# Weighting the gathered rows of four steps in one VectorE operation

**Profile.** How to read it: one execution, slowest core, us unless ns; L and a number is a source line. 1 busy time by engine, 2 the same in 40 slices (tenths; PEclk the granted TensorE clock), 3 DMA queues, 4 the chain that set the end, 5 groups by cost and what they waited for, 6 DMA issues and landing times. The chain is left out here.

```text
span 10089.6 us, 117858 instructions
## 1 busy us (share of the span) xinstructions
PE 6442.9 (64%) x24404; PEld 4283.4 (42%) x24405; DVE 5634.3 (56%) x10631; ACT 2319.2 (23%) x5562; POOL 5750.7 (57%) x6179
## 2 busy tenths in 40 slices
PE   1899915655135555837777467774688883956563
PEld 0455503433033343625555245553466661434442
DVE  7222205555667776566666756667466666044446
ACT  0111100000000000025555255553333332400001
POOL 0766657777027776007777167774277770067772
PEclk6999957777567876967777777777899996976666
DMA  0333325555113333035555255554244441333331
GB/s 12 115 119 124 124 72 157 156 156 151 45 61 103 103 103 115 17 97 160 153 153 153 69 148 153 153 153 124 68 126 126 126 121 51 146 109 103 103 102 60
DMA packets 627059, 1131.84 MB, mean 112 GB/s; under 512 B 256224, under 2 KB 364741, under 8 KB 607345
## 3 DMA queue, kind: packets, MB, share of 16 engines
q0 software_dynamic: 264640, 663.10, 23.7%
q1 hardware_dynamic: 348049, 456.05, 14.0%
q10 hardware_dynamic: 14112, 9.64, 0.4%
HBM read 926.77 MB, written 201.52 MB: 112 GB/s over the span
## 5 line engine op out<-in xcount | busy, mean ns | idle before, releaser
L1651 POOL DMA_INDIRECT ga_got<-h_table,src_at x1664 | 1689.3, 1015 | 1253.3 <-POOLq L1526 507.8
L1107 PE MATMUL ag_sum<-ag_got,ag_hot 128*128 128x257 f32 (+1 forms) x3328 | 1257.9, 543 | 893.2 <-DVE acc L1148 437.9
L1107 PEld LDWEIGHTS ag_sum<-ag_got,ag_hot 128*128 128x128 f32 x3328 | 858.9, 270 | 1292.4 <-DVE acc L1148 683.8
L1080 POOL DMA_INDIRECT ag_got<-kr_table,ag_at x832 | 809.2, 973 | 791.0 <-ACT ag_at L1091 537.9
L1080 POOL DMA_INDIRECT ag_got<-vr_table,ag_at x832 | 808.8, 972 | 673.5 <-ACT ag_at L1091 420.3
L1788 PE MATMUL ga_ps_sum<-ga_got,ga_hot 128*128 128x264 f32 x3328 | 1113.4, 483 | 61.7 <-DVE ga_got L1863 33.6
L2110 POOL DMA_INDIRECT ml_got<-p_table,ml_at x832 | 828.3, 996 | 544.4 <-ACT ml_at L2121 298.1
L1148 DVE TENSOR_TENSOR acc<-acc,ag_sum 128x257 f32 (+1 forms) x1664 | 703.0, 422 | 698.5 <-PE ag_sum L1107 537.1
L484 POOL DMA_INDIRECT sorted_rows<-sc_row,sc_at x782 | 753.1, 963 | 352.8 <-issue 194.1
L838 POOL DMA_INDIRECT hs_key<-kr_table,hs_at x832 | 794.2, 955 | 265.7 <-issue 242.5
L856 PE MATMUL hs_ps<-acc,hs_hot 128*128 x1664 | 602.8, 526 | 461.7 <-DVE hs_hot L872 461.6
(11 more groups left out here) (381 smaller groups left out, 9942.3 us busy)
## 6 DMA issues: line engine op xcount, KB each, us to landing
ga_place<-place_ext SPq DMA_DIRECT2D x416, 256.0 KB, 4.1
hs_place<-place_ext SPq DMA_DIRECT2D x208, 256.0 KB, 3.5
kr_table<-acc SPq DMA_DIRECT2D x49, 1024.0 KB
vr_table<-acc SPq DMA_DIRECT2D x49, 1024.0 KB
kr_table<-rp_out SPq DMA_DIRECT2D x49, 1024.0 KB, 3.9
ga_got<-h_table,src_at POOLq DMA_INDIRECT x1664, 2.8
ml_attr<-in_edge_attr SPq DMA_DIRECT2D x832, 32.0 KB
hs_key<-kr_table,hs_at POOLq DMA_INDIRECT x832, 3.1
```

The costliest lines, as they stand in the source:

```text
L1080: pool.indirect_dma_start(got[:, g, q, 0:table_row], None, table, bass.IndirectOffsetOnAxis(ap=at[:, g, q:q + 1], axis=0)).then_inc(s_got[ ...
L1107: nc.tensor.matmul(p_sum[:, g, q, 0:row], hot[:, way, q, :], got[:, way, q, 0:row], start=True, stop=True).then_inc(s_summed, 1)
L1651: pool.indirect_dma_start(got[:, slot(g) + q, :], None, k.h_table, bass.IndirectOffsetOnAxis(ap=k.src_at[:, s:s + 1], axis=0))\
```

**Starting point.**

| | before |
|---|---|
| median of 3 runs | 10164.72 us |
| lowest to highest | 10109.48 to 10170.3 us |
| profiled execution | 10091.65 us, span 10089.6 us |
| mean granted TensorE clock | 0.784 of full speed |
| busy: PE / DVE / ACT / POOL | 6442.9 / 5634.3 / 2319.2 / 5750.7 us |
| first and last gather of the two passes start at | 4508.9 and 6942.8 us |
| last addition of the two passes starts at | 6991.6 us |

**Computes.**

```python
h = (x @ W).reshape(N, HEADS, HID)            # 4 heads of 64
e_src = jnp.einsum('nhd,hd->nh', h, a_src)
e_dst = jnp.einsum('nhd,hd->nh', h, a_dst)
e = jax.nn.leaky_relu(e_src[src] + e_dst[dst], NEG_SLOPE)
m = jax.ops.segment_max(e, dst, num_segments=N)
ex = jnp.exp(e - m[dst])
denom = jax.ops.segment_sum(ex, dst, num_segments=N)
alpha = ex / (denom[dst] + EPS)
msg = h[src] * alpha[:, :, None]
out = jax.ops.segment_sum(msg, dst, num_segments=N)
```

**Modification.**

`scale` takes all four rows of a group in one `tensor_tensor` instead of two in each of two. It runs once per group, after the addition with `q == 1` (`q == 2` in the last group of a block), where before the halves ran after two successive additions. The semaphore `s_scaled` rises once per group, and TensorE waits for it before each of the group's four products.

```diff
@@ def sums(g):                      # TensorE
                 pe.wait_ge(s_hot, g + 1)
                 for q in range(GW):
-                    pe.wait_ge(s_scaled, 2 * g + 1 + q // 2)
+                    pe.wait_ge(s_scaled, g + 1)
                     if g >= 1:
                         pe.wait_ge(s_added, (g - 1) * GW + q + 1)
@@ VectorE
-            def scale(g, half):
-                if half == 0:
-                    dve.wait_ge(s_weight, g // PER + 1)
-                rows = got[:, slot(g) + 2 * half:slot(g) + 2 * half + 2, :]
+            def scale(g):
+                dve.wait_ge(s_weight, g // PER + 1)
+                rows = got[:, slot(g):slot(g) + GW, :]
                 heads = rows[:, :, 0:D].rearrange("p s (h d) -> p s h d", d=GHID)
-                factor = rows[:, :, D:D + H].unsqueeze(3).to_broadcast([P, 2, H, GHID])
+                factor = rows[:, :, D:D + H].unsqueeze(3).to_broadcast([P, GW, H, GHID])
                 v.tensor_tensor(heads, heads, factor, ALU.mult).then_inc(s_scaled, 1)
@@
-            for half in range(2):
-                scale(0, half)
+            scale(0)
@@
                     for q in range(GW):
                         add(g, q, windows[q])
                         late = 1 if j == PER - 1 else 0
-                        if q - late in (1, 2) and g + 1 < groups:
-                            scale(g + 1, q - late - 1)
+                        if q - late == 1 and g + 1 < groups:
+                            scale(g + 1)
                         if b + 1 < BLOCKS:
                             soft(b + 1, j * GW + q)
```

**Forecast.** The prediction took GpSimd's gathers to bound both attention passes, with VectorE's added work hidden in its waiting except 6 us at the pass ends. It expected 10155 us, the same within the spread of the runs, range 10100 to 10195 us.

**Outcome.** Run time went up by 1.1%.

The changed kernel takes 10274.07 us (median of 6 runs, 10192.35 to 10279.5) against 10137.1 us for the kernel before in the same comparison (10095.19 to 10176.93): a ratio of 1.0112 over all runs (the two medians alone would give 1.0135), with a 95% interval of 1.006 to 1.0164. It is slower by about 1%.

What follows compares the result with a forecast made beforehand.

Steps and rivals of the forecast that it cites:

- The gathers on GpSimd bound the passes: In both attention passes GpSimd's 1664 gathers set the pace; VectorE waits 428.2 us in 51 places, 8.4 us per block.
- A gather takes 1015 ns and 0.30 us of issue, 1.32 us a step: On GpSimd in both passes: one gather per step at this cost, 42 us for a block of 32 steps.
- Merging loses one filled gap on VectorE: On VectorE per group of four steps: 0.29 us lost, 0.05 won, some 0.24 us more, against 8.4 us waiting per block.
- Only the end of each pass shows that loss: After each pass's last gather: about 12 groups, 3 us, 6 us for both passes, under 0.1%.
- the chain on VectorE paces the passes or makes gathers wait for slots: Rival in the passes: 416 groups times 0.24 us add 100 us, about 10265 us; slower by over 1% given 0.05.

**Why the prediction was wrong.**

The forecast was 10155 us, the same within the spread of the runs; the changed kernel took 10274 us against 10137, a ratio of 1.0112.

The main cause of the measured outcome: **a gather of GpSimd is held while VectorE multiplies rows in SBUF by weights in SBUF, until that one operation has ended, and merging two operations of 0.685 us into one of 1.22 us raised the time for which these hold gathers from 112.8 to 198.8 us over both passes.** With some 12 us more in gathers held by two operations of the softmax that also have both inputs in SBUF, the gathers became 98 us longer in all (1689.3 to 1787.1 us). The passes run at the pace of the gathers, so all of it came through: with the merged operation the two passes took 97.8 us more from first to last gather. The proof is the same merged operation with its weights read from PSUM: of the gathers that began well inside a multiplication 290 of 290 were held with the weights in SBUF and none of 309 with the weights in PSUM, the mean gather fell from 1074 to 949 ns, each pass from 1145 to 1042 us, and the kernel took 10061 us, 0.9912 of the kernel before (0.9885 to 0.9939).

Point by point:

- *The gathers on GpSimd bound the passes, and VectorE waits for them.* Right. In the changed kernel VectorE waits 461.8 us for the scores of gathered rows, more than the 428.2 us before, and GpSimd waits for TensorE at most 0.3 us at a time.
- *A gather takes 1015 ns and 0.30 us of issue, 1.32 us a step, taken as fixed while VectorE's operation was made longer.* This is the step that failed: the gathers came to 1074 ns each. The 1015 ns were a mean over two kinds: gathers that met no multiplication, 946 ns, and held ones, up to 1484 ns. The mean was taken as the gather's own cost, so the cost on the one engine that set the pace was held constant. The kernel before already paid 112.8 us for it, and its trace showed it: the median of the gathers was 946 ns, and the gather at 5300.40 us took 1.31 us beside a multiplication that ran from 5300.20 to 5300.89.
- *Merging loses one filled gap on VectorE, 0.24 us per group or 1.9 us per block, in engine time that is free.* The mechanism was right, the size too large: with weights in PSUM, where no multiplication holds a gather, VectorE had 1.25 us per block less to wait with one multiplication than with two. Both kernels took the same time, 10061.47 and 10060.82 us.
- *Only the end of each pass shows that loss, 3 us each.* Right for this loss: from the last gather to the last addition of the second pass it was 48.8 us before (6942.8 to 6991.6) and 51.3 us after (7043.5 to 7094.8). The forecast of 10155 us is not quite the sum of its terms, as 10164.7 us, the median of the runs before it was made, and 6 us make 10171 us; the difference lies within the spread of the runs before.
- *If it ends slower, then because the chain on VectorE paces the passes or makes gathers wait for slots, 100 us.* The size came out by chance, by another road. With one signal per group and the multiplication in its late place, but cut in two operations back to back, the passes took 1096 us and the kernel 1.003 of the time before (0.9997 to 1.0063): order and signal made no gather longer or wait for a slot, and cost about 3 us at the end of each pass.

Why half as many operations hold so much more: a longer operation is met by more gathers (0.70 per operation against 0.41), and each that it meets waits longer. Before, 340 gathers were held at 832 operations, by 0.33 us on average; after, 290 at 416 operations, by 0.69 us. With the four rows still multiplied together in time, but as two operations of 0.686 us, 298 gathers were held, by 0.36 us: a held gather gets in between the two.

The measured difference of the medians, 137 us, also holds a part that is not the change's: the node products behind the passes, the same 404 matrix products, took 110 us at a granted TensorE clock of 0.92 in the profiled execution before and 188 us at 0.50 in the one after. Of the 181 us between the spans of these two executions, 78 are theirs and 103 the change's.

What stays open: which access of a gather is held. The runs show that the second input's place decides (SBUF or PSUM), not whether the gather reads its offsets or writes something. The multiplication's own writes into SBUF do not hold it, for they are the same with the weights in PSUM. For "SBUF — State Buffer" of the Trainium skill, section "Who interferes with whom", it would be the read. That section of the Trainium skill also says that a VectorE instruction with at most one SBUF input, outside its two-port modes, does not contend with GpSimd; the runs with weights in PSUM agree, with gathers at 948 and 949 ns. Nor does the addition of PSUM to the accumulator show among the operations that hold gathers, and it has the same kind of inputs.

**What to carry to other kernels.**

Before an operation is made longer on an engine that has time to spare, look at what runs beside it on the engine that has none: put the least, median and most of that engine's instruction beside its mean, and look up in the timeline what the long ones stand next to. Where GpSimd gathers at the limit, keep VectorE operations with two SBUF inputs short, or bring one input to PSUM; here the weights in PSUM were worth 0.9% against the kernel before, while merging two operations with both inputs in SBUF cost about 1%. A prediction that multiplies a mean by a count should ask first whether the mean is of one kind.

**What the runs showed of the hardware.**

- A gather held by a multiplication ends 0.82 us after the end of the multiplication with both inputs in SBUF, in all three kernels with weights in SBUF, and it took up to 1998 ns instead of 946. Every gather that began from 0.04 us after the start to 0.16 us before the end of such an operation was held (335 before, 290 after, 298 with two halves back to back). One that starts a little before the multiplication is not held by it, and of 29 that started within its first 0.03 us one was: with two halves back to back a gather at 5338.58 us took 0.95 us beside a multiplication that began at 5338.64.
- Two such operations back to back on VectorE let a held gather in between them: with halves of 0.686 us none was held for more than 518 ns, though the pair runs for 1.29 us.
- Reading the weights from PSUM costs the multiplication nothing: 1214 ns against 1219 for four rows, 679 against 685 for two.
